# Splitting a transposed activation straight out of PSUM behind the last two norms of a decoder kernel

## The chip, the cores and the metric

The kernel runs on one core of one Trainium2 chip. The metric is device time in microseconds (us), the median of several executions. Engines are named as in the profile: PE is the matrix engine, ACT the scalar engine, DVE the vector engine, POOL the general engine, SP the queue that issues most transfers.

## The reference, cut to what matters

Two decoder layers on 512 tokens (2 sequences of 256) with 512 features. Each of the six sublayers is `x = x + f(layernorm(x))`. The last two are cross-attention over 512 context rows plus the tokens themselves, and a mixture of eight experts of which the two with the highest gate values count:

```
x = x + _L1_xattn_ref(_layernorm(x), ctx, Wq, Wk, Wv, Wo)     # 16 heads of 96, 4 key heads
def _L1_ffn_ref(x, gate_w, expert_w):
    gate_logits = jnp.einsum('bsh,he->bse', x, gate_w)        # 8 logits for each token
    top_vals, top_idx = jax.lax.top_k(gate_logits, 2)
    probs = jax.nn.softmax(top_vals, axis=-1)
    w_e = jnp.einsum('bsk,bske->bse', probs, onehot(top_idx))
    expert_out = jnp.einsum('bsh,eho->bseo', x, expert_w)     # every expert on every token
    return jnp.einsum('bseo,bse->bso', expert_out, w_e)
```

## The kernel before

The residual `X` lies in SBUF as four row tiles of 128 tokens. From the first attention on, a float32 product is made of three products in a faster, rounded format: each operand is split into a high part (the value rounded) and a low part (the value minus its high part), and `product` adds high*high, high*low and low*high in one PSUM bank.

Every engine runs its own list of instructions in the order in which the code writes them; named semaphores (`wait_ge`, `then_inc`) tie the lists together. Nothing else sets the order.

The change touches what happens behind the norm of the cross-attention (stage 2) and the norm of the experts (stage 3). The same steps run at both places:

- DVE adds the last projection to `X`, takes statistics, and writes the normalised rows into `H`, a row tile at a time (`h_ready`). PE meanwhile runs `keep_running(19)`, products of the identity with itself that nobody reads.
- PE transposes `H` in 16 pieces into banks 0 to 3, one bank for each 128 features (k = 0 to 3). The four pieces of the last row tile release the banks one by one (`ht_psum`). Then comes `keep_running(6)`.
- ACT copies banks 0 and 2 into `HT` in SBUF, DVE copies banks 1 and 3 (`ht_act`, `ht_dve`). ACT then rounds `HT` into `HTH`, the high part (`ht_hi`), and DVE subtracts `HT - HTH` into `HTL`, the low part (`ht_lo`), both in four pieces.
- PE waits for all four copies (`ht_ready`). In stage 2 it then makes the new keys of head n = 0, for each k waiting for the low part of that k; heads 1 to 3, three query tiles and the scores of the attention follow. In stage 3 it first makes the gate logits of row tiles 0 and 1 from the unrounded `HT`, with two dummy products behind each, then row tile 0 of the first expert, logits 2, row tile 1, logits 3, row tiles 2 and 3, and the second expert. The logits share bank 4.
- DVE waits for all logits (`lg_psum`), picks the top two (`lg_diff`, after which bank 4 may be written again) and makes the weights `wexp`; then it adds each expert's tile to `X`. The next expert's weights are loaded when the last row tile of the one before in their buffer is done, rounded by ACT and subtracted by DVE (`expert_lo`).

## Time and profile before

| | us |
|---|---|
| median of 3 executions | 1201.78 |
| lowest and highest | 1201.77, 1203.25 |
| the profiled execution: its time | 1202.33 |
| the profiled execution: first to last instruction | 1200.1 |
| PE busy in that span | 1114.4 |

The stage-2 turn (last projection to first new key) lies at about 803 to 813 us of the span, the stage-3 turn at about 1095 to 1106 us, the experts from there to the end. The second attention fills 832 to 1094 us. A timeline row gives start, length, engine, line, operation, output and inputs, the count of instructions merged into it, and in brackets the idle time before it with what ended it. Matrix instructions overlap each other's tails, so the distance between two starts, not the length, is what one costs PE.

### The profile page before, as it was taken

The numbers are of one execution on the slowest core, as the hardware profiler recorded it, in microseconds if no ns is written. First come the engines' busy times: TensorE is split into PE (matmuls) and PEld (weight loads), VectorE is DVE, ScalarE is ACT, GpSimd is POOL, SyncE is SP. The second block draws the span as 40 slices with busy tenths as digits, with TensorE's granted clock in tenths as the row PEclk, the third lists the DMA queues.
The fourth block names the chain that finished last, engine by engine and source line by source line (L and its number), as shares of the span: only waits on it lengthen the run. The fifth ranks groups of instructions, "written<-read, shape, count | busy, mean of one in ns | idle before, by whom it ended". The sixth has DMA issues, their size and how long they took to land.

```text
span 1200.1 us, 17819 instructions
## 1 busy us (share of the span) xinstructions
PE 1114.4 (93%) x5934; PEld 891.7 (74%) x5934; DVE 875.7 (73%) x1480; ACT 604.9 (50%) x1231; POOL 489.7 (41%) x360
## 2 busy tenths in 40 slices
PE   3977867898999999999999999999899999989998
PEld 2433333377888888888888888787888889888887
DVE  6999988769868777787868777647676676655444
ACT  2523443345656656565646565543665655552110
POOL 2370000124655545464646555452656565550000
PEclk9788988899999999999999999999999999999999
DMA  8364144220010011111010100141103020211231
GB/s 322 125 220 140 53 154 165 76 84 18 19 58 27 23 52 31 52 31 44 26 57 17 41 16 14 62 140 34 54 19 91 18 86 4 50 55 48 70 105 70
DMA packets 41813, 83.12 MB, mean 69 GB/s; under 512 B 10211, under 2 KB 18916, under 8 KB 38564
## 3 DMA queue, kind: packets, MB, share of 16 engines
q1 hardware_dynamic: 40164, 77.24, 19.7%
q0 software_dynamic: 1600, 5.24, 1.4%
q8 instruction: 29, 0.48, 0.2%
q14 instruction: 20, 0.16, 0.0%
HBM read 71.59 MB, written 10.22 MB: 68 GB/s over the span
## 4 chain that ended last, share of the span: by engine, by line
PE 77%; DVE 12%; ACT 4%; issue 3%; POOL 2%; DMA 1%; SPq 0%; ACTq 0%; DVEq 0%; POOLq 0%
PE PS L1834 21%; PE PS L1836 20%; PE PS L1835 20%; PE PS L1965 9%; PE PS L1797 1%; PE PS L1641 1%; ACT arena L951 1%; PE PS L1623 1%; PE PS L1781 1%; ACT PTH L966 1%; DVE arena L1263 1%; PE PS L1692 1%; PE PS L1808 1%; DMA arena<-in_ctx 1%; PE PS L1750 1%
## 5 line engine op out<-in xcount | busy, mean ns | idle before, releaser
L673 POOL TENSOR_TENSOR arena<-arena,rsum 128x768 f32<-128x768 f32 x192 | 283.3, 1476 | 371.7 <-DVE rsum L1434 371.7
L966 ACT ACTIVATE PTH<-PS 128x384 fp32r<-128x384 f32 x384 | 168.0, 490 | 252.4 <-PE PS L1965 251.9
L1429 DVE TENSOR_REDUCE nmax<-PS 128x1 f32<-128x768 f32 x192 | 183.0, 953 | 117.2 <-PE PS L1836 116.1
L1479 DVE TENSOR_TENSOR PTL<-PS,PTH 128x384 fp32r<-128x384 f32 x384 | 194.5, 547 | 7.9 <-ACT PTH L966 7.2
L951 ACT ACTIVATE arena<-PS,nmax 128x768 f32<-128x768 f32 x192 | 174.2, 908 | 40.3 <-DVE nmax L1429 40.2
L1965 PE MATMUL PS<-identf,arena 128*128 128x128 f32 x1152 | 158.7, 273 | 7.4 <-DVE PTL L1479 3.7
L1965 PEld LDWEIGHTS PS<-identf,arena 128*128 128x128 f32 x1152 | 130.2, 140 | 11.0 <-POOL arena L673 5.5
L1834 PE MATMUL PS<-PTH,VSH 128*128 128x512 f32 (+1 forms) x198 | 81.0, 409 | 2.4 <-DVE OTL L1450 2.0
L658 POOL TENSOR_TENSOR WQL<-arena,WQH 128x512 fp32r<-128x512 f32 x44 | 57.2, 1302 | 60.2 <-ACT WQH L735 60.2
L1836 PE MATMUL PS<-PTH,VSL 128*128 128x512 f32 (+1 forms) x198 | 76.4, 386 | 0.0
L1834 PE MATMUL PS<-WOH,OTH 128*128 128x512 f32 (+1 forms) x180 | 74.2, 412 | 2.1 <-DVE OTL L1450 2.0
L1834 PE MATMUL PS<-HTH,WQH 128*128 128x512 f32 x176 | 73.6, 418 | 2.8 <-issue 2.8
L1835 PE MATMUL PS<-PTL,VSH 128*128 128x512 f32 (+1 forms) x198 | 76.0, 384 | 0.0
L1434 DVE RECIPROCAL rsum<-psum_exp 128x1 f32<-128x1 f32 x192 | 31.5, 164 | 58.9 <-ACT arena L951 51.5
L1835 PE MATMUL PS<-WOL,OTH 128*128 128x512 f32 (+1 forms) x180 | 71.0, 394 | 0.0
L1836 PE MATMUL PS<-WOH,OTL 128*128 128x512 f32 (+1 forms) x180 | 70.8, 394 | 0.0
L658 POOL TENSOR_TENSOR WOL<-arena,WOH 128x512 fp32r<-128x512 f32 (+1 forms) x48 | 69.8, 1454 | 0.0
L1836 PE MATMUL PS<-HTH,WQL 128*128 128x512 f32 x176 | 69.6, 396 | 0.0
L1835 PE MATMUL PS<-HTL,WQH 128*128 128x512 f32 x176 | 69.5, 395 | 0.0
L1444 DVE TENSOR_TENSOR QTL<-arena,QTH 128x512 fp32r<-128x512 f32 x37 | 62.3, 1685 | 9.6 <-ACT QTH L943 9.6
L1834 PE MATMUL PS<-PTH,VH 128*96 128x256 f32 x192 | 57.0, 297 | 3.5 <-DVE OTL L1450 3.5
L1836 PE MATMUL PS<-PTH,VL 128*96 128x256 f32 x192 | 54.5, 284 | 0.0
(274 smaller groups left out, 2559.2 us busy)
## 6 DMA issues: line engine op xcount, KB each, us to landing
arena<-in_wo SPq DMA_DIRECT2D x12, 1024.0 KB, 4.8
arena<-in_wq SPq DMA_DIRECT2D x44, 256.0 KB, 2.6
arena<-in_expert_w SPq DMA_DIRECT2D x8, 1024.0 KB, 4.8
arena<-in_wgu SPq DMA_DIRECT2D x11, 512.0 KB, 4.4
arena<-v_dram SPq DMA_DIRECT2D x8, 384.0 KB, 3.4
arena<-in_wd SPq DMA_DIRECT2D x4, 704.0 KB, 4.7
arena<-in_ctx SPq DMA_DIRECT2D x4, 512.0 KB, 3.5
arena<-in_ctx_t SPq DMA_DIRECT2D x2, 1024.0 KB, 10.7
```

What stands on the lines that cost most here:

```text
L658: pool.tensor_tensor(fr(lo), raw, hi, ALU.subtract).then_inc(s["w_ready"], heads)
L673: pool.tensor_tensor(PR[:, u % 4, :], PR[:, u % 4, :], rsum[:, u % 4:u % 4 + 1].broadcast_to([P, KEYS]), ALU.mult).then_inc(s["pn_ready"], 1)
L951: act.activation(PR[:, slot, :], SC[pair][:, 0:KEYS], ACT.Exp, bias=nmax[:, slot:slot + 1], accum_out=psum_exp[:, slot:slot + 1]).then_inc ...
L966: act.activation(fr(PTH[:, (u // 4) % 2, 3 * half:3 * half + 3, u % 4 * P:(u % 4 + 1) * P]), bank(B_PT[half])[:, 0:3 * P].rearrange("p (k ...
L1429: dve.tensor_reduce(nmax[:, slot:slot + 1], SC[pair][:, 0:KEYS], AX.X, ALU.max, negate=True)\
L1434: dve.reciprocal(rsum[:, slot:slot + 1], psum_exp[:, slot:slot + 1]).then_inc(s["rsum_ready"], 1)
L1444: dve.tensor_tensor(fr(QTL[:, j, :]), QT[:, j, :], QTH[:, j, :], ALU.subtract)\
L1479: dve.tensor_tensor(fr(PTL[:, (u // 4) % 2, ks, cols]), bank(B_PT[half])[:, 0:3 * P].rearrange("p (k c) -> p k c", k=3), PTH[:, (u // 4) % ...
L1834: pe.matmul(out, fr(xh), fr(yh), start=start, stop=False)
L1835: pe.matmul(out, fr(xh), fr(yl), start=False, stop=False)
L1836: return pe.matmul(out, fr(xl), fr(yh), start=False, stop=stop)
L1965: mm = pe.transpose(bank(B_PT[half])[:, k * P:(k + 1) * P], PR[:, u % 4, c * P:(c + 1) * P], identf[:])
```

## The change

In stages 2 and 3 the transposes go to banks 4 to 7. ACT rounds each bank directly into `HTH`, and DVE subtracts `HTH` from the bank directly into `HTL`; the copies into `HT` are gone. Stage 3 needs `HT` for the logits, so there ACT copies the four banks into `HT` afterwards, each once its low part is made. The dummy products behind the transposes fall from 6 to 2 and all move to bank 3. The first tile of each stage (head 0's keys; row tile 0 of the first expert) makes the two products that need only the high part for all four k first, waiting for `ht_hi`, and then the four that need the low part, waiting for `ht_lo`. In stage 3 the logits move to bank 7: 0 and 1 stand between row tiles 1 and 2 of the first expert, 2 and 3 between row tiles 2 and 3; the dummy products between them are gone, and only row tile 3 of the second expert waits for `lg_diff`.

```diff
 # ACT
             def transposed(i):
+                if i >= 2:
+                    for k in range(KT):
+                        act.wait_ge(s["ht_psum"], KT * i + k + 1)
+                        act.activation(fr(HTH[:, k, :]), bank(4 + k), ACT.Copy).then_inc(s["ht_hi"], 1)
+                    for k in range(KT if i == 3 else 0):
+                        act.wait_ge(s["ht_lo"], KT * (i - 1) + k + 1)
+                        act.activation(HT[:, k, :], bank(4 + k), ACT.Copy).then_inc(s["ht_act"], 1)
+                    return
 # DVE
             def transposed(i):
+                if i >= 2:
+                    for k in range(KT):
+                        dve.wait_ge(s["ht_hi"], KT * (i - 1) + k + 1)
+                        dve.tensor_tensor(fr(HTL[:, k, :]), bank(4 + k), HTH[:, k, :], ALU.subtract)\
+                           .then_inc(s["ht_lo"], 1)
+                    return
 # PE
+            def columns_product(out, k, lo, xh, xl, yh, yl):
+                if not lo:
+                    pe.wait_ge(s["ht_hi"], k + 1)
+                    pe.matmul(out, fr(xh), fr(yh), start=k % KT == 0, stop=False)
+                    return pe.matmul(out, fr(xh), fr(yl), start=False, stop=False)
+                pe.wait_ge(s["ht_lo"], k + 1)
+                return pe.matmul(out, fr(xl), fr(yh), start=False, stop=k % KT == KT - 1)
...
             transposed(2)
-            keep_running(6)
-            ht_ready(2)
+            keep_running(2)
             pe.wait_ge(s["w2_ready"], 1)
-            for n in range(KV2):
+            for lo in (False, True):
                 for k in range(KT):
-                    if n == 0:
-                        pe.wait_ge(s["ht_lo"], KT + k + 1)
+                    mm = rows_product(bank(0)[0:HD2, :], KT + k, lo, WK2H[:, k, 0:HD2], WK2L[:, k, 0:HD2],
+                                      HTH[:, k, :], HTL[:, k, :])
...
             transposed(3)
-            keep_running(6)
-            ht_ready(3)
+            keep_running(2)
...
-            for r in range(2):
-                logits(r)
-                for _ in range(2):
-                    pe.matmul(bank(5)[:, 0:P], identf[:], identf[:], start=True, stop=True)
...
-                    if e == 1 and not banks_used:
-                        pe.wait_ge(s["lg_diff"], 1)
...
+                        elif e == 1 and r == RT - 1:
+                            pe.wait_ge(s["lg_diff"], 1)
...
-                        if not banks_used and e == 0 and r < 2:
-                            mm = logits(r + 2)
-                            if r == 1:
+                        if not banks_used and e == 0 and r in (1, 2):
+                            for q in (2 * r - 2, 2 * r - 1):
+                                mm = logits(q)
+                            if r == 2:
                                 mm.then_inc(s["lg_psum"], 1)
```

`rows_product` is the same as `columns_product` with the roles of the two operands exchanged: its high pass takes `xh*yh` and `xl*yh`, its low pass `xh*yl`.

PE behind the transposes of stage 2, before the change (`WK2H`, `WK2L` are the key weights):

```order
L1616 MATMUL PS<-identf 128x128 x6
L1834 MATMUL PS<-HTH,WK2H 96x512 [waits w2_ready,ht_lo,ht_dve,ht_act]
L1835 MATMUL PS<-HTL,WK2H 96x512
L1836 MATMUL PS<-HTH,WK2L 96x512
L1834 MATMUL PS<-HTH,WK2H 96x512 [waits ht_lo]
```

PE at the same place, of the change:

```order
L1630 MATMUL PS<-identf 128x128 x2
L1851 MATMUL PS<-HTH,WK2H 96x512 [waits ht_hi,w2_ready]
L1852 MATMUL PS<-HTH,WK2L 96x512
L1851 MATMUL PS<-HTH,WK2H 96x512 [waits ht_hi]
L1852 MATMUL PS<-HTH,WK2L 96x512
L1851 MATMUL PS<-HTH,WK2H 96x512 [waits ht_hi]
L1852 MATMUL PS<-HTH,WK2L 96x512
L1851 MATMUL PS<-HTH,WK2H 96x512 [waits ht_hi]
L1852 MATMUL PS<-HTH,WK2L 96x512
L1854 MATMUL PS<-HTL,WK2H 96x512 [waits ht_lo] x4
```

The first product no longer waits for a low part or for all copies; the four products with `HTL` have moved behind the eight with `HTH`, twelve as before.

ACT in stage 3, before the change, from the last evacuation of the attention to the exponential of the gate:

```order
L1015 ACTIVATE OTH<-PS 96x256 [waits ot_psum]
L718 ACTIVATE HT<-PS 128x512 [waits ht_psum] x2
L724 ACTIVATE HTH<-HT 128x512 [waits ht_act]
L724 ACTIVATE HTH<-HT 128x512 [waits ht_dve,ht_act]
L724 ACTIVATE HTH<-HT 128x512 [waits ht_act]
L724 ACTIVATE HTH<-HT 128x512 [waits ht_dve,ht_act]
L1063 ACTIVATE gate_e<-gate_e 128x4 [waits lg_diff]
```

ACT at the same place, of the change:

```order
L1023 ACTIVATE OTH<-PS 96x256 [waits ot_psum]
L718 ACTIVATE HTH<-PS 128x512 [waits ht_psum] x4
L721 ACTIVATE HT<-PS 128x512 [waits ht_lo] x4
L1071 ACTIVATE gate_e<-gate_e 128x4 [waits lg_diff]
```

The roundings moved ahead of the copies and take their input from PSUM; ACT makes all four copies, behind them. On DVE two copies and four subtractions have become four subtractions at either stage.

PE behind the transposes of stage 3, before the change (`gw` are the gate weights, `EXWH` and `EXWL` the expert's):

```order
L1616 MATMUL PS<-identf 128x128 x6
L2099 MATMUL PS<-gw,HT 128x8 [waits gw_in,ht_dve,ht_act]
L2099 MATMUL PS<-gw,HT 128x8 x3
L2106 MATMUL PS<-identf 128x128 x2
L2099 MATMUL PS<-gw,HT 128x8 x4
L2106 MATMUL PS<-identf 128x128 x2
L1834 MATMUL PS<-EXWH,HTH 128x512 [waits ht_lo,exw_ready]
L1835 MATMUL PS<-EXWL,HTH 128x512
```

PE at the same place, of the change, with the logits where they stand now, behind row tile 1:

```order
L1630 MATMUL PS<-identf 128x128 x2
L1860 MATMUL PS<-EXWH,HTH 128x512 [waits ht_hi,exw_ready,gw_in]
L1861 MATMUL PS<-EXWL,HTH 128x512
...
L1863 MATMUL PS<-EXWH,HTL 128x512 [waits ht_lo] x4
...
L2135 MATMUL PS<-gw,HT 128x8 [waits ht_act]
L2135 MATMUL PS<-gw,HT 128x8 x7
```

Sixteen logit products are left in number; eight of them and four dummy products no longer stand ahead of the first expert.

## Rows read from the trace of the kernel before

**Rows 1.** The page: PE's busy time, the granted clock in 40 slices.
```profile
PE 1114.4 (93%) x5934; PEld 891.7 (74%) x5934; DVE 875.7 (73%) x1480; ACT 604.9 (50%) x1231; POOL 489.7 (41%) x360
PEclk9788988899999999999999999999999999999999
```

**Rows 2.** PE's waits, 812 to 1095 us: total, times, longest.
```profile
PE PS L1834 <- DVE OTL L1450: 5.5, 6, 2.0
...
PE PS L1834 <- DVE HTL L1144: 0.8, 1, 0.8
```

**Rows 3.** Timeline of stage 2, ACT, DVE and PE.
```profile
810.21 1.09 ACT L718 ACTIVATE HT<-PS 128x512 f32<-128x512 f32 x2 [3.88 <-PE PS L1623]
810.32 1.29 DVE L1140 COPY HT<-PS 128x512 f32<-128x512 f32 x2 [0.53 <-PE PS L1623]
810.34 1.50 PE L1616 MATMUL PS<-identf 128*128 128x128 f32 x12
811.18 2.19 ACT L724 ACTIVATE HTH<-HT 128x512 fp32r<-128x512 f32 x4
811.85 2.50 DVE L1144 TENSOR_TENSOR HTL<-HT,HTH 128x512 fp32r<-128x512 f32 x4 [0.24 <-ACT HTH L724]
812.68 0.45 PE L1834 MATMUL PS<-HTH,WK2H 128*96 128x512 f32 x1 [0.84 <-DVE HTL L1144]
815.51 0.40 PE L1834 MATMUL PS<-HTH,WK2H 128*96 128x512 f32 x1
```

**Rows 4.** Timeline: last low part of the first queries; first scores.
```profile
827.91 0.69 DVE L1421 TENSOR_TENSOR QTL<-arena,QTH 128x512 fp32r<-128x512 f32 x1
...
832.22 0.40 PE L1834 MATMUL PS<-EKH,QTH 96*128 96x512 f32 x1
```

**Rows 5.** Timeline of stage 3, ACT and PE.
```profile
1101.91 1.08 ACT L718 ACTIVATE HT<-PS 128x512 f32<-128x512 f32 x2 [9.22 <-PE PS L1623]
1103.41 1.03 PE L2099 MATMUL PS<-gw,HT 128*128 128x8 f32 x8
1104.30 0.69 PE L2106 MATMUL PS<-identf 128*128 128x128 f32 x4
1106.08 0.47 PE L1834 MATMUL PS<-EXWH,HTH 128*128 128x512 f32 x1
1108.94 0.95 PE L2099 MATMUL PS<-gw,HT 128*128 128x8 f32 x8
1109.75 0.48 PE L1834 MATMUL PS<-EXWH,HTH 128*128 128x512 f32 x1
1116.28 0.39 PE L1834 MATMUL PS<-EXWH,HTH 128*128 128x512 f32 x1
1119.05 0.39 PE L1834 MATMUL PS<-EXWH,HTH 128*128 128x512 f32 x1
```

**Rows 6.** Timeline, DVE: the logits, the adds, the next expert's low part.
```profile
1113.60 0.19 DVE L1573 COPY logit<-PS 128x32 f32<-128x32 f32 x1 [7.55 <-PE PS L2099]
1117.95 2.73 DVE L1598 SCALAR_TENSOR_TENSOR X<-PS,wexp,X 128x512 f32<-128x512 f32 x4
1126.27 2.29 DVE L1560 TENSOR_TENSOR EXWL<-arena,EXWH 128x2048 fp32r<-128x2048 f32 x1 [5.59 <-ACT EXWH L1067]
```

**Rows 7.** One line's instructions: duration ns min/median/max.
```profile
L718 ACT ACTIVATE HT<-PS x8: 369/592/597, 21.2 to 1102.4; 128x512 f32<-128x512 f32 x6, 128x256 f32<-128x256 f32 x2
L1144 DVE TENSOR_TENSOR HTL<-HT,HTH x12: 682/686/693, 247.3 to 1105.4; 128x512 fp32r<-128x512 f32 x12
L1450 DVE TENSOR_TENSOR OTL<-PS,OTH x46: 668/691/693, 304.6 to 1078.6; 128x512 fp32r<-128x512 f32 x31, 96x512 fp32r<-96x512 f32 x15
```

**Rows 8.** Windows: busy us of PE, PEld, DVE, ACT, POOL; granted clock, DMA.
```profile
810.00:815.00 5.00, 4.16 (x27) 3.35 (x26) 4.44 (x7) 3.16 (x6) 0.00 (x0) 1.00 0.00 0
1100.00:1105.00 5.00, 4.98 (x43) 4.64 (x43) 4.10 (x8) 3.09 (x6) 0.46 (x1) 1.00 0.00 0
```

**Rows 9.** One line at both clocks, early in the kernel: min/median/max ns.
```profile
L1641 PE MATMUL PS<-arena x64: 592/592/1110, 37.0 to 148.0; 128*96 128x512 f32 x64
```

More of the change, by code:

```diff
@@ L1572, in _ @@
             dve.wait_ge(s["lg_psum"], 1)
-            step(dve.tensor_copy(logit[:], bank(4)[:, 0:RT * NEXP].rearrange("p (r e) -> p r e", r=RT)))
+            step(dve.tensor_copy(logit[:], bank(7)[:, 0:RT * NEXP].rearrange("p (r e) -> p r e", r=RT)))
             for r in range(RT):
@@ L1615, in keep_running @@
                 for _ in range(n):
-                    pe.matmul(bank(4)[:, 0:P], identf[:], identf[:], start=True, stop=True)
+                    pe.matmul(bank(3)[:, 0:P], identf[:], identf[:], start=True, stop=True)
             def transposed(i, rows=range(RT)):
@@ L1622, in transposed @@
                     for k in range(KT):
-                        mm = pe.transpose(bank(k)[:, r * P:(r + 1) * P], H[:, r, k * P:(k + 1) * P], identf[:])
+                        mm = pe.transpose(bank(k + 4 * (i >= 2))[:, r * P:(r + 1) * P],
+                                          H[:, r, k * P:(k + 1) * P], identf[:])
                         if r == RT - 1:
@@ L1830, in _, with rows_product @@
             new_values1(3)
+            def rows_product(out, k, lo, xh, xl, yh, yl):
+                if not lo:
+                    pe.wait_ge(s["ht_hi"], k + 1)
+                    pe.matmul(out, fr(xh), fr(yh), start=k % KT == 0, stop=False)
+                    return pe.matmul(out, fr(xl), fr(yh), start=False, stop=False)
+                pe.wait_ge(s["ht_lo"], k + 1)
+                return pe.matmul(out, fr(xh), fr(yl), start=False, stop=k % KT == KT - 1)
+            def columns_product(out, k, lo, xh, xl, yh, yl):
+                if not lo:
+                    pe.wait_ge(s["ht_hi"], k + 1)
+                    pe.matmul(out, fr(xh), fr(yh), start=k % KT == 0, stop=False)
+                    return pe.matmul(out, fr(xh), fr(yl), start=False, stop=False)
+                pe.wait_ge(s["ht_lo"], k + 1)
+                return pe.matmul(out, fr(xl), fr(yh), start=False, stop=k % KT == KT - 1)
             def product(out, xh, xl, yh, yl, start, stop):
@@ L2110, in two_experts @@
                     pe.wait_ge(s["exw_ready"], 2 * i + e + 1)
-                    if e == 1 and not banks_used:
-                        pe.wait_ge(s["lg_diff"], 1)
                     for r in range(RT):
+                        rows = slice(r * P, (r + 1) * P)
                         if banks_used:
                             pe.wait_ge(s["me_added"], RT * (2 * i - 2 + e) + r + 1)
-                        for k in range(KT):
-                            if not banks_used and e == 0 and r == 0:
-                                pe.wait_ge(s["ht_lo"], 2 * KT + k + 1)
-                            rows = slice(r * P, (r + 1) * P)
-                            mm = product(bank(4 * e + r), HTH[:, k, rows], HTL[:, k, rows], EXWH[:, e, k, :],
-                                         EXWL[:, e, k, :], k == 0, k == KT - 1)
+                        elif e == 1 and r == RT - 1:
+                            pe.wait_ge(s["lg_diff"], 1)
+                        if not banks_used and e == 0 and r == 0:
+                            for lo in (False, True):
+                                for k in range(KT):
+                                    mm = columns_product(bank(0), 2 * KT + k, lo, HTH[:, k, rows], HTL[:, k, rows],
+                                                         EXWH[:, 0, k, :], EXWL[:, 0, k, :])
+                        else:
+                            for k in range(KT):
+                                mm = product(bank(4 * e + r), HTH[:, k, rows], HTL[:, k, rows], EXWH[:, e, k, :],
+                                             EXWL[:, e, k, :], k == 0, k == KT - 1)
                         mm.then_inc(s["me_psum"], 1)
-                        if not banks_used and e == 0 and r < 2:
-                            mm = logits(r + 2)
-                            if r == 1:
+                        if not banks_used and e == 0 and r in (1, 2):
+                            for q in (2 * r - 2, 2 * r - 1):
+                                mm = logits(q)
+                            if r == 2:
                                 mm.then_inc(s["lg_psum"], 1)
```

7 lines of the change are left out of this document (6 added, 1 removed).

## Prediction

> **What bounds the kernel now.** I read the page first: PE is busy 1114.4 of 1200.1 us, and its granted clock is full in all later slices [rows 1]. Then PE's waits behind stage 2: over 283 us the longest entry of four is 5.5 us in all, and the shortest is the 0.8 us wait of the first new key [rows 2]. So from stage 2 to the end PE is the engine that everything follows, and what lets PE reach its first useful product sooner should move all that comes later. That holds only if nobody else is just in time, which I check below. Last I read the two turns in the timeline, because there PE waits or runs dummy products.
>
> Stage 2 [rows 3]: ACT takes its first bank at 810.21. Four steps in a row stand between that and PE: copy (to about 810.8), the second copy, rounding (from 811.18), subtraction (from 811.85). The first key product starts at 812.68, the second head at 815.51. PE fills with 12 passes of dummies (six products of two passes) from 810.34 and idles 0.84.
>
> Stage 3 [rows 5]: the same chain starts at 1101.91. PE runs logits from 1103.41, dummies from 1104.30, and again both, until the first expert starts at 1106.08. By then its low parts have long begun, so here the copies and the fill are what delays it.
>
> **The change, part by part.** Let t = 0 be the start of ACT's first bank. Nothing ahead of it changes (same norm, same 16 transposes, other banks), so it stays at 810.21 and 1101.91.
>
> *Rounding from PSUM.* An ACT pass over a 128x512 bank is 0.59 (median 592 ns, [rows 7]); two take 1.09 [rows 3], so one follows another by 0.50. High parts are ready at 0.59, 1.09, 1.59 and 2.09.
>
> *Subtraction from PSUM.* Four subtractions out of SBUF take 2.50, each 0.69 [rows 3, 7], a step of 0.60. The first started at 811.85, as ACT's first rounding ended (811.18 plus a little over 0.6, four of them taking 2.19), so I add 0.04 at most and start it at 0.63. The same operation with a PSUM operand has a median of 691 ns against 686 out of SBUF [rows 7], so I take the same step. Low parts are ready at 1.32, 1.92, 2.52 and 3.12.
>
> The Trainium skill (Perfetto Trace Analysis, Optimizing Scalar/DVE Operations) says that DVE pays about 65 ns more per instruction on PSUM than on SBUF. By that rule the last low part would come some 0.26 later, the last low product would start at about 3.5 instead of 3.38, and the gain over both places would be 0.3 smaller; the two medians do not show it.
>
> *PE's first tile.* A 512-column pass costs 0.23: a row tile of 12 passes takes 2.77 (1116.28 to 1119.05, [rows 5]). A product that had to wait starts 0.14 after its releaser (subtraction to 812.54, product 812.68, [rows 3]). Two high passes per k take 0.46, less than ACT's step of 0.50, so PE follows ACT: the last pair starts at 2.09 + 0.14 = 2.23 and ends at 2.69. The low passes stand at 2.69, 2.92, 3.15 and 3.38; the last needs 3.12 + 0.14 = 3.26 and is not late. The tile is through at 3.61.
>
> *Stage 2.* Head 1 starts at 810.21 + 3.61 = 813.82 instead of 815.51: **1.69 gained**.
>
> *Stage 3.* Row tile 1 starts at 1101.91 + 3.61 = 1105.52. Then follow 2.77 (row tile 1), two logits of 0.81 each (1108.94 to 1109.75), a tile behind logits of 2.86 (1106.08 to 1108.94, the same start behind small products), two logits, and another 2.86 [rows 5]: 1105.52 + 2.77 + 1.62 + 2.86 + 1.62 + 2.86 = 1117.25. The second expert began at 1119.05: **1.80 gained**. Of it 0.9 is the eight dummy passes no longer run (12 take 1.50, so some 0.11 each).
>
> *Fewer dummies.* From 6 to 2 behind the transposes: they only filled the wait (12 passes 1.50; now four, over about 0.5 after the transposes, ahead of a product at 0.73). They cost nothing unless the clock falls (below).
>
> *ACT's four copies in stage 3.* They run behind the roundings, from about 2.0 to 4.0, so to 1106. The logits want them at 1108.3: hidden, with 2 us to spare. What is queued behind them on ACT is the gate's exponential, needed far later. In stage 2 ACT next waits for the first new key.
>
> *Later logits.* DVE's copy of them moves from 1113.60 to about 1117.25 - 2.86 + 0.15 = 1114.5. The whole gate took 4.35 (1113.60 to 1117.95, [rows 6]), so the weights are there at 1118.9, adds over at 1121.6. Behind them on DVE stands the low part of the third expert, at 1126.27 - 1.8 = 1124.5 when its transfer and rounding are through: 2.9 to spare. The wait for bank 7, now ahead of row tile 3 of the second expert (1117.25 + 3 x 2.77 = 1125.6), finds it free. The chain of expert weights starts from PE's last row tile and moves with it: transfers cost nothing more.
>
> *Are the first scores ready?* PE would reach them at 832.22 - 1.69 = 830.5. DVE, whose list ends there with the low part of the first queries, was done at 828.60 [rows 4]; 1.9 is left even if DVE did not move at all, and it is released by PE, so it moves. The keys and weights it starts with were loaded before the turn; later transfers are issued from PE's progress.
>
> *Sum.* 1.69 + 1.80 = 3.49. After a wait the first product cost a little more than 0.23, so I take off 0.1 and forecast 3.4. The profiled execution would go from 1202.33 to 1198.9; the median of 1201.78 stands 0.55 below that execution, so the forecast is **1198.4**.
>
> *Bounds of the unknown.* Worst, if every one of the eight waits of a first tile cost the 0.14 of a stopped product: 1.1 less at each place, a gain of 1.3. Best, if PE never stopped after 0.59: 12 x 0.23 + 0.59 = 3.35, 0.26 more each, a gain of 4.0. I am nearer the upper one because PE's step (0.46) and ACT's (0.50) almost agree, so a wait is short when it comes. The spread of the three executions (1.5) widens this by some tenths.
>
> **Rivals.**
>
> *The stage-2 gain is swallowed in the attention.* Then only 1.8 remains, 1200.0. For it: PE does wait there now and then, 5.5 us in six waits for one line of DVE [rows 2]. Against: these engines are released by PE's own scores, and the transfers too, so the pattern should move as a whole.
>
> *The change does not do what it says.* ACT and DVE might not read PSUM at full pace beside each other, as though each subtraction had to end before the next rounding: 4 x (0.59 + 0.69) = 5.1, and the tile through at 5.5 instead of 3.61. The gain would be 3.4 - 2 x 1.9, about nothing: 1201.8. Against: the two copies on ACT (1.09) and the two on DVE (1.29) already overlap, out of neighbouring banks, at 0.59 and 0.69 each [rows 3].
>
> *Slower: the clock falls at the turns.* With fewer dummies PE's work thins out around its wait. The clock was full (1.00) in both stretches, with 0.84 idle in one [rows 8]. At the lower level the same product takes 1110 ns instead of 592 [rows 9], a factor of 1.88, so 0.2 is lost on each pass of 0.23. From 17 passes on (3.4 / 0.2) the gain is gone; from 29 it is slower by more than 0.2%. If it stayed low for the first four tiles after one turn (48 passes, 9.6 us lost), the time would be 1208.0. Against: the new wait is short, and dummies ahead of the transposes (19) stay; PE's share of idle time gets smaller.
>
> The Trainium skill (TensorE: Matmul & The Clock Gate, Part 1) says that an idle array is throttled to half rate and that activity releases it. It is the rule behind this rival; by the clock in the windows, this case's trace shows no fall over the wait of 0.84.
>
> **How the numbers follow.** The forecast has a chance of 0.78 (0.03 of it ending under 0.2%), the swallowed gain 0.11, no effect 0.07, the clock 0.04. About 0.2% (2.4 us) is what a measurement of this kernel can tell from no change. That gives faster 0.75, same 0.03 + 0.11 + 0.07 = 0.21, slower 0.04. The range goes from a gain of 4.2 (the best sum and part of the spread) to one of 1.4, which holds the swallowed gain and nearly the worst sum: 1197.6 to 1200.4.
>
> **What would show it.** In the trace of the changed kernel: first key product 0.7 to 0.8 after ACT's first rounding; head 1 about 3.6 after it; the second expert 15.3 after it; DVE's subtraction steps at 0.60; scores 1.7 sooner; the granted clock 1.00 at both turns; PE's waits in the attention unchanged. The forecast is wrong if the low products wait, if the subtraction from PSUM has a longer step, or if the attention (832 to 1094) gets longer by what the turn saved.

## The result, and the profile after

On the same chip, in turn, the changed kernel takes 1196.56 us (median of five executions, 1195.87 to 1198.81) and the kernel before 1202.03 (five, 1201.77 to 1203.49). The ratio is 0.9952, with a 95% interval of 0.9940 to 0.9964. Faster, as forecast, but by 5.5 us where the sum said 3.4: the median lies 1.0 below the range.

The profiled execution took 1198.81, span 1197.0, so it is the slowest of its five. First the page of the changed kernel: busy time, and the granted clock in 40 slices of 30 us.

```profile
PE 1110.1 (93%) x5910; PEld 888.7 (74%) x5910; DVE 874.9 (73%) x1476; ACT 604.2 (50%) x1231; POOL 490.9 (41%) x360
...
PEclk9798989999999999999999999999999999999999
```

PE is busy for 4.3 us less than in [rows 1] with 24 records fewer. PE's waits between 812 and 1095 us (total, times, longest):

```profile
PE PS L1867 <- DVE OTL L1464: 5.5, 6, 2.0
PE PS L1998 <- POOL arena L673: 3.6, 4, 2.3
```

The longest entry is that of [rows 2], to the tenth; PE's wait for HTL, 0.8 there, is gone. Next the timeline of stage 2 on ACT, DVE and PE, which answers to [rows 3], and the first scores [rows 4]:

```profile
810.44 2.07 ACT L718 ACTIVATE HTH<-PS 128x512 fp32r<-128x512 f32 x4 [4.07 <-PE PS L1637]
...
811.07 2.48 DVE L1148 TENSOR_TENSOR HTL<-PS,HTH 128x512 fp32r<-128x512 f32 x4 [1.05 <-ACT HTH L718]
...
810.57 0.61 PE L1630 MATMUL PS<-identf 128*128 128x128 f32 x4
811.18 0.45 PE L1851 MATMUL PS<-HTH,WK2H 128*96 128x512 f32 x1
...
813.10 1.08 PE L1854 MATMUL PS<-HTL,WK2H 128*96 128x512 f32 x4
814.02 0.40 PE L1867 MATMUL PS<-HTH,WK2H 128*96 128x512 f32 x1
...
830.74 0.40 PE L1867 MATMUL PS<-EKH,QTH 96*128 96x512 f32 x1
```

One step, the rounding, stands between ACT's first bank and PE's first product where there were four; the subtraction runs beside it. DVE starts 0.63 after ACT, PE 0.74 after it. The eight high products run without a break from 811.18 to 813.10, the four low ones follow at once, and the second head starts 3.58 after ACT (5.30 before). Stage 3, against [rows 5, 6]:

```profile
1100.41 2.07 ACT L718 ACTIVATE HTH<-PS 128x512 fp32r<-128x512 f32 x4 [9.22 <-PE PS L1637]
1102.33 2.10 ACT L721 ACTIVATE HT<-PS 128x512 f32<-128x512 f32 x4
...
1101.04 2.48 DVE L1148 TENSOR_TENSOR HTL<-PS,HTH 128x512 fp32r<-128x512 f32 x4 [1.05 <-ACT HTH L718]
...
1101.15 0.47 PE L1860 MATMUL PS<-EXWH,HTH 128*128 128x512 f32 x1
...
1103.10 1.09 PE L1863 MATMUL PS<-EXWH,HTL 128*128 128x512 f32 x4
1104.03 0.40 PE L1867 MATMUL PS<-EXWH,HTH 128*128 128x512 f32 x1
...
1106.80 1.85 PE L2135 MATMUL PS<-gw,HT 128*128 128x8 f32 x16
1108.50 0.48 PE L1867 MATMUL PS<-EXWH,HTH 128*128 128x512 f32 x1
1111.37 1.85 PE L2135 MATMUL PS<-gw,HT 128*128 128x8 f32 x16
...
1115.93 0.39 PE L1867 MATMUL PS<-EXWH,HTH 128*128 128x512 f32 x1
```

The second expert starts 15.52 after ACT's first bank, where it was 17.14. Behind the gate, on DVE, and at the end:

```profile
1113.25 0.19 DVE L1587 COPY logit<-PS 128x32 f32<-128x32 f32 x1 [9.73 <-PE PS L2135]
...
1117.60 2.73 DVE L1612 SCALAR_TENSOR_TENSOR X<-PS,wexp,X 128x512 f32<-128x512 f32 x4
1124.28 2.29 DVE L1574 TENSOR_TENSOR EXWL<-arena,EXWH 128x2048 fp32r<-128x2048 f32 x1 [3.95 <-ACT EXWH L1075]
...
1193.78 0.75 DVE L1612 SCALAR_TENSOR_TENSOR X<-PS,wexp,X 128x512 f32<-128x512 f32 x1 [2.02 <-PE PS L1869]
```

So the two turns give 1.72 and 1.62, 3.34 together, as the prediction had them to a tenth or two in all (1.69 and 1.80, less 0.1). The rest of the 5.5 must come from where nothing was changed, and this is what the experiments are about. A first trace of it stands in the same profile. Four windows of PE alone, of the changed kernel (length, busy time with instructions, granted clock, DMA):

```profile
285.00:290.00 5.00, 2.42 (x11) 0.93 0.00 0
290.00:295.00 5.00, 5.00 (x22) 0.73 0.09 30
855.00:860.00 5.00, 2.71 (x17) 0.93 0.00 2
860.00:865.00 5.00, 5.00 (x32) 0.73 0.02 3
```

The clock is not full in all later slices. A slice of 30 us prints a 9 from 90% on, and a fall of some microseconds to half (1.2 instead of 2.4 GHz) disappears in it. The granted clock of 0.73 over the second and the fourth window is a mean: full for a part of it, half for the rest. What PE did ahead of the second fall:

```profile
858.86 1.18 PE L1998 MATMUL PS<-identf,arena 128*128 128x128 f32 x6 [2.29 <-POOL arena L673]
859.69 0.56 PE L1867 MATMUL PS<-PTH,VH 128*96 128x256 f32 x1
```

It waited 2.29 us for POOL. POOL's own rows say why: the probabilities of unit 7 stand behind three subtractions for the low values.

```profile
854.44 2.93 POOL L682 TENSOR_TENSOR VL<-arena,VH 128x384 fp32r<-128x384 f32 x3
857.35 2.88 POOL L673 TENSOR_TENSOR arena<-arena,rsum 128x768 f32<-128x768 f32 x2
```

The kernel before has the same wait at 858 to 860 us, and its trace the same kind of fall: granted clock 0.66 in the window from 860 to 865. The prediction had not looked there.

### The profile page after: what moved, and what is told of

Read it like the earlier page. It is cut to its first block, busy times and chain, and to the rows that moved or that the text cites. A ratio compares the mean times of both kernels' runs of the same rounds, so it can differ in the third digit from the quotient of the medians.

```text
span 1197.0 us, 17760 instructions
## 1 busy us (share of the span) xinstructions
PE 1110.1 (93%) x5910; PEld 888.7 (74%) x5910; DVE 874.9 (73%) x1476; ACT 604.2 (50%) x1231; POOL 490.9 (41%) x360
## 4 chain that ended last, share of the span: by engine, by line
PE 78%; DVE 14%; issue 4%; ACT 3%; POOL 1%; DMA 1%; SPq 0%; ACTq 0%; DVEq 0%; POOLq 0%
PE PS L1867 20%; PE PS L1869 20%; PE PS L1868 20%; PE PS L1998 9%; PE PS L1687 1%; PE PS L1812 1%; ACT arena L959 1%; PE PS L1637 1%; PE PS L1656 1%; ACT PTH L974 1%; DVE arena L1226 1%; PE PS L1796 1%; DVE arena L1277 1%; DVE arena L1103 1%; DVE arena L1114 1%
```

## The experiments

Theory A: the change is worth its turns (3.3 us) and something small outside the span; what the medians differ by beyond that is falls of the clock behind PE's waits in places that the change doesn't touch. Theory B: the changed kernel has a further property that is worth 1.5 to 2 us. Of each kernel the table gives the mean and the median of its executions (their number in brackets), and from its one profile the start of the attention (first probability transpose), the time from ACT's first bank of stage 2 to that of stage 3, the time from there to the last add, and where behind 264 us, while PE had work, the clock fell (us of the span). "Before" takes all 126 executions, of all comparisons, "changed" all ten. The comparisons ran on more than one chip; the mean of the kernel before lies between 1202.5 and 1203.2 in each of them, with a standard error of 0.3 to 0.5, so the rows can be set side by side. "Filled" means dummy products in PE's waits, as told below; in the kernels called all filled no wait of over 1.01 us is left behind 264 us.

| kernel | mean (n) | median | attention starts | stage 2 to 3 | 3 to last add | falls |
|---|---|---|---|---|---|---|
| before, all | 1202.91 (126) | 1202.67 | 263.35 | 291.70 | 94.99 | 860 |
| before, repeated | 1202.91 (11) | 1203.13 | 262.07 | 290.10 | 95.00 | 289 |
| changed, both | 1197.56 (10) | 1197.46 | 262.37 | 289.97 | 93.37 | 289, 859 |
| changed, repeated | 1198.16 (5) | 1198.34 | 264.57 | 288.47 | 93.38 | none |
| stage 2 alone | 1199.67 (6) | 1200.26 | 263.62 | 289.68 | 94.99 | 858 |
| stage 3 alone | 1200.30 (7) | 1200.10 | 263.01 | 291.68 | 93.36 | 860 |
| before, attention filled | 1202.25 (11) | 1202.09 | 264.10 | 291.75 | 94.99 | 1079 |
| changed, attention filled | 1197.46 (5) | 1196.69 | 262.79 | 288.43 | 93.36 | none |
| changed, no dummies | 1202.02 (11) | 1202.47 | 262.25 | 292.93 | 93.37 | 289, 808, 1077, 1098 |
| changed, low not last | 1199.81 (11) | 1200.10 | 263.29 | 289.18 | 94.59 | none |
| before, all filled | 1201.07 (12) | 1200.97 | 264.25 | 290.11 | 95.00 | none |
| changed, all filled | 1197.02 (6) | 1196.79 | 262.17 | 288.48 | 93.37 | none |
| changed, six dummies | 1199.33 (9) | 1199.55 | 264.50 | 289.12 | 94.01 | none |
| before, all but the turn filled | 1200.90 (12) | 1200.72 | 262.30 | 290.10 | 94.99 | none |
| stage 2 alone, filled | 1198.47 (12) | 1198.38 | 262.68 | 288.48 | 94.99 | none |
| stage 3 alone, filled | 1199.01 (10) | 1198.82 | 262.38 | 290.10 | 93.36 | none |
| before, end filled | 1202.39 (12) | 1202.11 | 263.16 | 291.65 | 94.99 | 861 |
| changed, end filled | 1197.33 (7) | 1196.83 | 262.61 | 288.41 | 93.37 | none |

The standard error of a mean is 0.15 for the first row and 0.2 to 0.55 for the others. From the start of the attention to ACT's first bank of stage 2 it is 546.8 to 546.9 us in every profile without a fall at 289 or 808, and 548.1 with the one at 289. So two things vary between executions of one program: the start of the attention, by 2.5 us over these profiles (262.07 to 264.57) though no edit touches what lies ahead of it, and the falls behind it.

### The two kernels again

No edit. Expected of the kernel before and of the changed one:

> The kernel before, unchanged, as a control. Theory A (the change is worth what the two turns give, 3.4 us, and the other 2 us of the measured difference are scatter of the part ahead of 803 us, which no edit touches): difference to the kernel before 0, but single executions scatter by 2 to 3 us, and the granted clock of each goes with its time. Theory B (the difference of 5.5 us is a property of the changed kernel): difference 0 as well, with scatter well under 2 us, so that scatter can't be the explanation.

> The changed kernel once more. Theory A: 3.4 us below the kernel before in the middle of the executions (1198 to 1199), with some as low as 1196. Theory B: 5 to 6 us below again, 1196 to 1197.

Measured: the kernel before against itself, ratio 1.0002 [0.9992, 1.0012]; the changed one 0.9955 [0.9942, 0.9969], 4.9 below the median there. So the difference is no accident of the first five. But the same program takes anything from 1199.9 to 1206.9 us, in clumps, and the profiles show two sources: the 2.5 us of the start, which the expectation had named, and the falls. The fourteen executions above 1205.9, which alone lift the mean of before by 0.45, were never profiled; where they lose their time is not shown. The repeated kernel before has no fall at 860 us, but one at 289:

```profile
285.00:290.00 5.00, 2.73 (x12) 0.90 0.00 0
290.00:295.00 5.00, 5.00 (x23) 0.76 0.19 49
```

The stage 2 to 3 column shows the price of the fall at 860: 290.10 without, 291.70 with it. The one at 289 costs 1.2 (from the start of the attention to stage 2 it is 548.08 here and 546.86 in the first profile of before).

### Each half alone

The diffs are those of the change, restricted to one stage:

```diff
-                if i >= 2:
+                if i in (2,):        # the other kernel: (3,)
```

> Only stage 2 changed (direct rounding and subtraction, low parts last, 2 dummies); stage 3 as before. Theory A: 1.6 to 1.7 us below the kernel before. Theory B: half or more of 5.5, 2.5 to 4, or the smaller half if the surplus sits in stage 3. In the profile the second head starts 3.6 us after ACT's first rounding, as in the full change, and the expert stretch is as before.

> Only stage 3 changed (direct split, low parts last, 2 dummies, logits between the row tiles); stage 2 as before. Theory A: 1.6 to 1.8 us below the kernel before (the profile of the full change gave 15.5 from ACT's first rounding to the second expert against 17.1). Theory B: 2.5 to 4, so that with stage 2 alone it adds up to 5.5.

Measured: 0.9964 [0.9952, 0.9977] and 0.9972 [0.9961, 0.9983], 3.2 and 2.6 below the mean of before. In the profiles each turn is worth what it is in the changed kernel (first key 1.7 sooner relative to ACT; 93.36 to the last add). Each half exceeds its turn, by 1.5 and 1.0 with a standard error of 0.4, and both lie where theory B put them (2.5 to 4), not theory A. Their sum of 5.8 agrees with the 5.4 of the whole within its standard error of 0.7, so these times by themselves would allow a surplus that is shared out between the two turns. Against that stand the landmarks, which show nothing of it at either turn; the halves on filled ground, below, are the better test.

### The waits of the attention filled

In the first head group of each attention, dummy products where PE waits; the same edit in the kernel before and in the changed one:

```diff
+                        fill = ({6: 2, 7: 8} if first else {5: 6}).get(u, 0) if not tail else 0
+                        if fill and not first:
+                            pe.wait_ge(s["q_raw"], 7)
+                        for _ in range(fill):
+                            pe.matmul(bank(6)[:, 0:P], identf[:], identf[:], start=True, stop=True)
                         pe.wait_ge(s["pn_ready"], U + 1)
...
+                        for _ in range(0 if first or tail or u != 5 else 5):
+                            pe.matmul(bank(6)[:, 0:P], identf[:], identf[:], start=True, stop=True)
```

> The kernel before, with dummy products where PE waits in the first head group of each attention: six ahead of the probability transposes of unit 5 and five behind them in the first attention (waits of 1.64 and 1.34 us), two and eight ahead of those of units 6 and 7 in the second (waits of 0.78 and 2.31 us). They stand in waits, so PE's work on the path stays the same. Theory A (the granted clock falls behind these waits in some executions, by 1.2 to 1.6 us each time, and this makes the steps of 1.5 to 2 us between executions): the clock is 1.00 in every window behind them, the median is 1 to 2 us below the kernel before's (about 1201.5 to 1202), and the executions agree within about 1 us apart from what the first 260 us do. Theory B (the steps have nothing to do with these waits): the same median as before and the same scatter of 3 us and more; a dummy that outlasts its wait would cost up to 0.3 us.

> The changed kernel with the same dummy products in the same waits of the two attentions. Theory A: with the falls of the clock taken from both kernels, only the turns (3.3 us in the profiles) and the 0.4 us outside the span are left between them, so this one is 3.5 to 3.9 us below the filled kernel before, and not 5.0 to 5.5. Theory B (the surplus of 1.5 us belongs to the changed kernel, by something in its order or banks that no landmark shows): the difference of the filled pair stays 5 us or more.

Measured: 0.9990 [0.9981, 0.9999] and 0.9954 [0.9938, 0.9971]. The difference of the pair is 4.8 by the means, 5.4 by the medians, not 3.5 to 3.9: theory A missed here, and with a standard error of 0.6 the 4.8 decides for neither. The profile of the filled kernel before suggests why. The clock is full behind the filled waits, and falls behind a later one, the 2.0 us for the last head's OTL at the end of the second attention (windows of PE as above, then two rows of its timeline):

```profile
860.00:865.00 5.00, 4.47 (x36) 1.00 0.02 5
1078.00:1082.00 4.00, 3.30 (x10) 0.74 0.96 406
1082.00:1086.00 4.00, 4.00 (x16) 0.83 0.20 84
```

```profile
1078.70 0.47 PE L1834 MATMUL PS<-WOH,OTH 96*128 96x512 f32 x1 [2.00 <-DVE OTL L1450]
...
1080.76 0.63 PE L1835 MATMUL PS<-WOL,OTH 96*128 96x512 f32 x1
```

Products of 0.40 take 0.63 for a while, 1.6 us in all (291.75 against 290.10).

### No dummies at the turns

```diff
-            keep_running(19)
             transposed(2)
-            keep_running(2)
```

and the same at stage 3.

> The changed kernel without any dummy product at the two turns: neither the 19 ahead of the transposes nor the 2 behind them. The dummies are on nobody's path, since PE waits for the norm. If the clock were full at the turns whatever PE does (theory: dummies are for nothing), the time is that of the changed kernel, within 0.5 us. If PE's activity there holds the clock (the rival of the prediction), PE is idle for some 6 us ahead of each norm's end, the granted clock of the windows behind the turn falls, the transposes and the first tiles take longer, and it is slower by 1.5 us for each turn at least (about 1.2 to 1.6 us is what a fall costs in the attention): 1201 or more.

Measured: 0.9994 [0.9984, 1.0003], 4.5 above the changed kernel: nearly the whole gain is gone. The clock falls at both turns, as the rival of the prediction had it, once the 19 dummies that spoke against it are left out. Windows of PE, and the transposes of stage 2:

```profile
805.00:810.00 5.00, 1.72 (x8) 0.80 0.46 188
810.00:815.00 5.00, 4.66 (x23) 0.86 0.00 0
...
1078.00:1082.00 4.00, 4.00 (x11) 0.50 0.94 389
...
1100.00:1105.00 5.00, 3.68 (x16) 0.50 0.00 0
```

```profile
808.28 3.47 PE L1637 MATMUL PS<-identf,H 128*128 128x128 f32 x16 [4.92 <-DVE H L1130]
```

The same transposes in the all-filled kernel before:

```profile
809.19 2.25 PE L1623 MATMUL PS<-identf,H 128*128 128x128 f32 x16 [0.68 <-DVE H L1122]
```

PE idles 4.92 and then runs 16 transposes in 3.47; behind the dummies they take 2.25. ACT starts 1.1 later for it (its idle time ahead of the first bank is 5.18 instead of 4.07), and as much again at stage 3 (10.34 instead of 9.22). So a turn without dummies costs 1.1, not the 1.5 at least that was expected, and the two explain 2.2 of the 4.5. In this profile a long fall at 1077 costs 3.3 more (292.93 less the changed kernel's 288.47 and those 1.1 of stage 3). It lies behind the 2.0 us wait at the end of the attention, ahead of the dummies left out in stage 3, and whether leaving dummies out makes it more frequent is not shown; the remaining 2.3 of the mean is open. The tiles behind the turns are hardly touched. The Trainium skill (TensorE: Matmul & The Clock Gate, Part 1) has an idle array throttled to half rate and released by activity; this trace agrees, with 3.47 against 2.25.

### The low rows not last

```diff
                 if not lo:
-                    pe.wait_ge(s["ht_hi"], k + 1)
+                    pe.wait_ge(s["ht_lo"], k + 1)
+                    return product(out, xh, xl, yh, yl, k % KT == 0, k % KT == KT - 1)
...
-            for lo in (False, True):
+            for lo in (False,):
```

> The changed kernel, but the first tile of each turn takes its three products per k together again, and so waits for each low part (low parts ready at 1.32, 1.92, 2.52, 3.12 us after ACT's start). By the prediction's steps the first product starts at 1.32 + 0.14 and twelve passes of 0.23 follow, 4.2 us after ACT's start instead of 3.6: 0.6 to 0.65 us later at each turn, 1.2 to 1.3 us in all, so 1.2 above the changed kernel and about 2.1 to 2.4 us below the kernel before by the turns. Theory B (the surplus is a property of the changed order, such as low products last): more than 2.5 us above the changed kernel.

Measured: 0.9972 [0.9959, 0.9985], 2.3 above the changed kernel (expected 1.2 to 1.3), 3.1 below before. In the profile the turn of stage 2 costs 0.71 more, near what was worked out (289.18 against 288.47, the clean changed kernel), the stretch behind ACT's first bank of stage 3 1.22 (94.59 against 93.37). The first product waits for DVE, 1.47 after ACT's 810.14, and in stage 3 a second wait shows up behind it, for the low part of the third expert:

```profile
811.61 0.44 PE L1861 MATMUL PS<-HTH,WK2H 128*96 128x512 f32 x1 [0.73 <-DVE HTL L1148]
...
1127.06 0.49 PE L1861 MATMUL PS<-EXWH,HTH 128*128 128x512 f32 x1 [0.27 <-DVE EXWL L1574]
```

In the changed kernel EXWL ends at 1124.28 + 2.29 = 1126.57 and PE comes for it at 1127.02: 0.45 to spare, where it was 1.58 before (1128.56 and 1130.14). The margin shrank with the transfer of these weights, from its issue to ACT's rounding. First the issue and the rounding here, then in the changed kernel:

```profile
1115.88 11.45 SPq L592 DMA_DIRECT2D arena<-in_expert_w  x2
1122.61 1.92 ACT L1075 ACTIVATE EXWH<-arena 128x2048 fp32r<-128x2048 f32 x1 [7.96 <-DMA arena<-in_expert_w]
```

```profile
1116.27 11.45 SPq L592 DMA_DIRECT2D arena<-in_expert_w  x2
1122.26 1.92 ACT L1075 ACTIVATE EXWH<-arena 128x2048 fp32r<-128x2048 f32 x1 [7.22 <-DMA arena<-in_expert_w]
```

That is 6.7 us here, 6.0 there and 4.9 in the kernel before (1119.39 to 1124.25); stage 3 alone has 4.8 (1117.37 to 1122.13), so the longer transfer is no fixed price of the change. The issue comes 16.56 after ACT's first bank instead of 15.86, so the order itself is worth 0.70 in stage 3 too; the other 0.5 is the slow transfer, which used up the margin in this one profile.

### Everything filled

As above, and in both kernels seven dummies ahead of the last projection of the second attention. The kernel before also gets three more behind the transposes of stage 2, for its idle 0.84:

```diff
+                for _ in range(7 if first else 0):
+                    pe.matmul(bank(3)[:, 0:P], identf[:], identf[:], start=True, stop=True)
                 for r in range(RT):
                     project_out(g, r, LAST_BANKS[r], range(GH - 1), last=True)
...
             transposed(2)
-            keep_running(6)
+            keep_running(9)
```

> The filled kernel before, with seven more dummy products in the 2.0 us wait at the end of the second attention (there the clock fell in the profile of the first filled kernel, 0.74 and 0.83, and cost 1.6 us) and nine instead of six dummies behind the transposes of stage 2, which fill its idle 0.84 us. Nothing is added to the path. If the falls behind these waits make the scatter, the clock is 1.00 from 264 us to the end, and the median is 0.5 to 1.5 us below that of the filled kernel before (1202.1). If they don't, the median stays at 1202.

> The changed kernel with dummies in the same waits, the 2.0 us at the end of the second attention among them. Theory A (what the pair differed by beyond the turns was the luck of which wait a fall of the clock follows): the difference of this pair is the 3.34 us of the turns and the 0.4 us outside the span, 3.7 us, within 0.5. Theory B (a property of the changed kernel that no landmark shows): 4.8 us or more, as in the unfilled pairs.

Measured: 0.9983 [0.9971, 0.9994] and 0.9948 [0.9932, 0.9964]; the pair differs by 4.1 by the means and 4.2 by the medians. That is within the 0.5 of theory A, but with a standard error of 0.4 the 4.8 of theory B is only made unlikely. The median of the kernel before lies 1.1 below that with the attention filled, as expected, and the clock is full in every window of 2 us from 264 us to PE's last product. Two rows of ACT and one of DVE measure the turns on this ground, of the kernel before:

```profile
811.14 1.08 ACT L718 ACTIVATE HT<-PS 128x512 f32<-128x512 f32 x2 [4.07 <-PE PS L1623]
...
1101.25 1.08 ACT L718 ACTIVATE HT<-PS 128x512 f32<-128x512 f32 x2 [9.22 <-PE PS L1623]
...
1196.25 0.75 DVE L1598 SCALAR_TENSOR_TENSOR X<-PS,wexp,X 128x512 f32<-128x512 f32 x1 [2.02 <-PE PS L1836]
```

and of the changed one:

```profile
809.04 2.07 ACT L718 ACTIVATE HTH<-PS 128x512 fp32r<-128x512 f32 x4 [4.07 <-PE PS L1637]
...
1097.52 2.07 ACT L718 ACTIVATE HTH<-PS 128x512 fp32r<-128x512 f32 x4 [9.22 <-PE PS L1637]
...
1190.89 0.75 DVE L1612 SCALAR_TENSOR_TENSOR X<-PS,wexp,X 128x512 f32<-128x512 f32 x1 [2.02 <-PE PS L1869]
```

From ACT's first bank of stage 2 to the last add: 385.11 before, 381.85 changed. The change is worth 3.26 there. What still scatters here is the start: the 24 executions of the filled kernel before, of this form and the next, lie within 2.7 us (1199.66 to 1202.32), and the starts of all profiles within 2.5.

### Six dummies instead of two

```diff
             transposed(2)
-            keep_running(2)
+            keep_running(6)
```

and the same at stage 3.

> The changed kernel with six dummy products instead of two behind the transposes of each turn (12 passes, which took 1.50 us in the kernel before). They start 0.13 us after ACT, so the first product can start at 1.6 instead of 0.74, and twelve passes of 0.23 follow: the first tile is through 4.4 us after ACT's start instead of 3.58. So 0.8 us later at each turn, 1.6 us above the changed kernel, if dummies that outlast the wait are on the path (the step of the sum that gave them 0.9 us in stage 3). If they only take the place of stops between the high products, less than 0.5 us in all.

Measured: 0.9969 [0.9955, 0.9983], 1.8 above the changed kernel; expected 1.6. In the profile each turn is 0.65 longer (289.12 against 288.47, 94.01 against 93.37, the clean changed kernel), a little less than 0.8: the first product starts 1.38 after ACT and not 1.6. Dummies that outlast the wait are on the path.

### The turn not filled

The all-filled kernel before with `keep_running(6)` again:

> The kernel before with all the dummies of the all-filled one but the three more behind the transposes of stage 2, so that PE's idle 0.84 us ahead of the first key product is back, and nothing else. Theory C (this wait, which the change takes away, is itself followed by a fall of the clock in some executions): mean and median 0.5 to 0.9 us above the all-filled kernel before (mean 1201.07, median 1200.97), so 1201.6 to 1202.0, with an upper tail. Theory A' (only the waits of the attention count, and the three dummies do nothing): the same as the all-filled one, 1200.9 to 1201.3.

Measured: 0.9984 [0.9976, 0.9993], mean 1200.90 against 1201.07 with the turn filled. Theory C falls on this ground: with the longer waits filled, the idle 0.84 that the change removes costs no clock (0.2 less, standard error 0.3, where 0.5 to 0.9 more was expected). With them open it was not tried alone.

### Each half, and each end, on filled ground

> The kernel with the new turn at stage 2 alone, and the dummy products in the waits of both attentions and at the end of the second. Theory A (falls of the clock behind those waits made the halves look larger than their turns): it lies below the filled kernel before (mean 1200.98 over 24 executions) by its turn and its part of what lies outside the span, 1.72 and 0.15, so by 1.9, mean 1199.1. Theory B (the halves are worth what the unfilled runs said): 3.0 to 3.4 below, 1197.8.

> The same with the new turn at stage 3 alone. Theory A: 1.62 and 0.16, so 1.8 below the filled kernel before, mean 1199.2; the two halves then sum to 3.7, what the filled pair shows. Theory B: 2.7 or more below, 1198.3.

Measured: 0.9964 [0.9951, 0.9976] and 0.9969 [0.9956, 0.9982]. Against the filled kernel before (mean 1200.98 over the 24 executions of its two forms) stage 2 alone is 2.5 below, stage 3 alone 2.0; expected 1.9 and 1.8. Their profiles give 288.48 and 93.36, the clean turns. Both halves have come down from the 3.2 and 2.6 of unfilled ground, stage 3 to what theory A says, stage 2 to 0.6 above it, twice its standard error of 0.3. Their sum, 4.5, is 0.5 above the filled whole, within its standard error of 0.5.

The last two have the seven dummies at the end of the second attention alone:

> The kernel before with the seven dummies in the 2.0 us wait at the end of the second attention alone. If falls of the clock behind this wait are the larger part of what the fills gave the kernel before (1.35 of 2.0 by the means), it is 1 to 1.6 us below the kernel before, mean 1201.4 to 1202.0, and the executions near 1206.5 get fewer or go. If the fills only work together, since a fall moves on to the next wait, less than 0.7 us.

> The changed kernel with the seven dummies in that one wait. If the surplus is that the kernel before has more falls there, this gives the changed kernel less, 0 to 0.6 us (mean 1197.0 to 1197.6), and the difference to the one filled in the same way is 3.7 to 4.5 us instead of 5.4. If the wait costs both alike, it is 1.0 to 1.6 us below the changed kernel.

Measured: 0.9996 [0.9983, 1.0009], 0.5 below the kernel before; and 0.9954 [0.9936, 0.9971], 0.2 below the changed one, each within its uncertainty. The pair differs by 5.1 by the means (standard error 0.5), above the 3.7 to 4.5 that was expected if the surplus sat here. So this wait alone is not where it sits. In the profile of the first the clock falls at 861, behind a wait that was left open. None of its twelve executions lies near 1206.5, nor do any of the 35 of the other three forms of the kernel before with dummies in its waits, against 14 of 126 without.

## Why the prediction was right about the turns, and too small

**Rounding and subtracting from PSUM: right.** ACT's step is (2.07 - 0.59) / 3 = 0.49 (forecast 0.50), DVE's (2.48 - 0.69) / 3 = 0.60, and its start 0.63 after ACT, all as forecast. The eight subtractions with a PSUM operand have a median of 680 ns (679 to 692), against the 686 of those out of SBUF [rows 7]. The rule of the Trainium skill (Perfetto Trace Analysis, Optimizing Scalar/DVE Operations), 65 ns more per instruction from PSUM, does not hold in this trace, where one of the two operands lies in PSUM; the medians that the prediction went by were the better guide. The rival that ACT and DVE would serialise is refuted by the same rows.

**PE's first tile: right.** The high products run at PE's own step of 0.23 to 0.24 behind ACT's roundings, the low ones did not wait for DVE: head 1 at 3.58 (3.61). What the order is worth was tested alone: 0.7 at each stage.

**Stage 3: 1.62 instead of 1.80.** Two row tiles behind logits took 2.87 each, as taken, but two logits took 1.70 instead of 1.62 (1106.80 to 1108.50), and row tile 1 began 3.62 behind ACT. The copies were hidden, the gate ran as forecast (logits 12.84 after ACT, forecast 12.6), and bank 7 was free. That the transfers of the expert weights "move with" PE held for their issue only: the third expert's low part started 23.87 after ACT (1124.28), not 22.6, as its transfer took 6.0 us instead of 4.9. It cost nothing because 0.45 was to spare.

**Fewer dummies: right, and the rival's condition was right too.** Four more at each turn cost 0.65; without the 19 ahead of the transposes the clock falls at both turns, 1.1 us each.

**Swallowed in the attention: no.** Scores came 20.30 after ACT instead of 22.01, and 1.63 of the 1.71 reached stage 3.

**The profiled execution: in part luck.** It was forecast at 1198.9 and took 1198.81. Against the profile of before, the turns and what lies outside the span gave their part, but the start of the attention was 0.98 earlier and the stretch behind it 1.21 longer, with a fall at 289 that the other did not have; these two all but cancel by chance.

**The step that failed** is the last of the sum: that the median moves by what the turns give, and that the spread of three executions "widens this by some tenths". Its ground, "its granted clock is full in all later slices", was read off slices that cannot show a fall of a few microseconds; the trace of before had one, worth 1.6 us, in its attention. The clock stands in the prediction only as a rival at the turns, and at nothing elsewhere. Two terms were missing:

- *Outside the span.* Time less span is 2.22 us on average in the kernel before, 2.07 with either half, 1.85 in the changed kernel: 0.37 gained. It is the same within 0.04 in every variant of each (also without dummies, and with 28 products more), so it is not the number of PE's products. What it is stays open.
- *Falls of the clock.* The 126 executions of before have a mean of 1202.91 and the ten of the changed kernel 1197.56: 5.4 apart, with 3.26 from the turns and 0.37 from outside. Of the remaining 1.7, filling PE's waits takes away 1.4 (standard error 0.6): the filled pair is 1200.98 and 1197.02, 4.0 apart (standard error 0.4), against the 3.6 of the two known terms. The fills gave the kernel before 1.9 us and the changed one 0.5. In the profiles with waits left open the clock fell behind 264 us in all five that have the old turn at stage 2 (before, its repeat, stage 3 alone, and the attention or the end filled), but in only two of seven with the new one (dummies at the turns kept); in all five profiles with the longer waits filled it never did.

Shown: the falls come behind PE's waits, cost 1.2 to 1.6 us each, and are gone from the profiles, with 1.9 us of the kernel before's mean, when all longer waits are filled. That they make most of the surplus is likely, not certain: 1.4 of 1.7, with a standard error of 0.6. That a fall moves to another wait when one is filled rests on one profile (1079 us), and it may have come there anyway. The fills also cut the slow end and leave the fast one: the filled kernel before runs from 1199.66 to 1202.32, while 71 of the 126 unfilled executions lie above that, and the fastest is 1199.9. The fastest of either kind differ by 4.0 (1199.90 and 1195.87) and, filled, by 3.7 (1199.66 and 1195.95).

Open: why the kernel before meets more of these falls than the changed one, though their waits in the attention are the same to 0.02 us. On filled ground it is not the idle time that the change removes, and it is not the last wait by itself. The mean granted clock that is on record for all but five of these executions doesn't decide it: with the fills it rises from 0.9784 to 0.9799 in the kernel before and from 0.9792 to 0.9810 in the changed one (standard error 0.0008), where one fall like that at 860 is worth 0.0014 (0.34 of 5 us in 1200); so by the clock the fills took away about as much from either. Nor does it order the executions of one kernel: the 64 of before at 0.980 run from 1200.55 to 1204.41. There is one profile of each kernel beside many times, so how often falls come is known from few. Filling the waits of the changed kernel is no proven gain: 1197.02 against 1197.56, with a standard error of 0.5.

## What to carry to other kernels

Price a turn of engines from rows and trust that sum for the turn; but what the median moves by also holds the clock behind every longer wait of the matrix engine, also where nothing was changed. So before forecasting, look at windows of a few microseconds behind each wait of over 1 us (a slice that prints 9 hides a fall), and take the range from many executions, not from three. To measure a gain of 2 or 3 us more cleanly, fill those waits with dummy products in both kernels and compare these; what scatters ahead of them stays.

## What the runs showed of the hardware

- The clock of the matrix engine falls to half behind waits of 1.3 to 2.3 us in some executions of the same program and not in others: of the same wait of 2.3 us the profiles show both (granted clock 0.66 and 1.00 in the window from 860 to 865). Identical programs spread over 7.0 us (1199.90 to 1206.91).
- With the waits of the attention filled, the one profile has no fall at 860 us but one at 1079, behind the next wait of 2.0 us; with that filled too, five profiles have none.
- The same program reached its first attention after 262.37 us in one execution and after 264.57 in another.
- DVE's subtraction of a 128x512 tile took 680 ns (median) with one operand in PSUM and 686 with both in SBUF, with ACT reading the neighbouring banks at its full pace.
- The transfer of one expert's weights took 4.8 us from issue to rounding in one profile and 6.0 and 6.7 in others.
- The changed kernel needs 0.37 us less outside its span than the other, in every variant; each half of the change brings about half of it.
